# A two-block transformer on one core: the path between a batch's two head passes by halves, expert rows gathered by records, two loop tiles loaded ahead of the barrier

## The chip, the cores and the metric

The kernel runs as one program on one core of a Trainium2 chip. The metric is device time in microseconds of one execution. Three executions of the kernel before took 2960.75 to 2965.35 us, median 2962.23 us.

## The reference, cut to what matters

Four batches (B=4) of T=1024 tokens with D=256 channels go through two blocks. Each is an adaLN block: normalise, scale and shift by a modulation that comes from a condition vector, and add the sublayer's output times a gate.

```
x = x + ga * attn0(ln(x)*(1+ca)+sa)        # block 0: one head, softmax over the query axis
x = x + gb * ffn0(ln(x)*(1+cb)+sb)         # FP4-rounded SwiGLU, 256 -> 704 -> 256
h = ln(x)*(1+ca')+sa'
x = x + ga' * shaped(h)                    # 16 heads of 16: beta*softmax + alpha*Id - gamma*mean
h = ln(x)*(1+cb')+sb'
x = x + gb' * layer(h)

layer(h):  h = h + attention(ln1(h))       # 16 heads of 16, causal, with Wq, Wk, Wv, Wp
           f = ln2(h)                      # flat: [B*T, D]
           w, e = softmax(top2(f @ gate_W + gate_b))
           h + sum over the 2 chosen of 8 experts of w * (gelu(f@W1[e]+b1[e]) @ W2[e] + b2[e])
```

Block 1 thus has two passes of 16 causal heads per batch: the shaped attention and the layer's own. Between them lie a norm, a modulation, a second norm (ln1) and the projections to q, k and v.

## The kernel before, in words

**Order of the work.** The kernel's order is made by a planner before anything is built. `job(eng, name, *args, cost, after, lag)` describes one step with its engine, an estimated cost, the steps that it must follow and a lag for a transfer. Jobs stand in eight lanes (maxima, scores, products, middle, first block, last, tiles, start; `lanes_of`, L589), each in a fixed order per engine. `Flow` (L457) walks through time: for each engine it takes, of the heads of the lanes that could start within `REACH` of the earliest, the one with the longest weighted path left (`urgency`, with one of the eight `WEIGHTS` per lane), less `TURN` for a change of kind. The result is one instruction order per engine; each engine then runs its list, and waits on semaphores for what others must have done.

**Head passes.** Batch b has passes i=2b (shaped) and i=2b+1 (the layer's), each of four groups of four heads, 32 groups in all. `split_jobs` cuts q and k into three bfloat16 parts over units u of 512 columns (`split_a`, `split_b` on ScalarE, `split_d` on VectorE, `split_c` on POOL), SyncE writes them to DRAM (`split_out`, parts_d), and the job `stack` (L1039) loads both halves of a group's tokens as qs and ks. A group then has: max (TensorE L2312) and `max_out` (VectorE L2026); scores (L2342, L2346) and their exp (ScalarE L1523); products with the values (L2360), which `group_values` on POOL (L1284) has scaled; `turn_p` (L2328), `normalise` on VectorE and `norm_add` on POOL (L1310), by halves (chunks) of the tokens.

**Path between the passes** (`middle_jobs`, L234). After the last group of pass 2b: `stats3` (VectorE L1674, L1680) over all eight token tiles, one `root_c` (POOL, L1207 and L1209) for the reciprocal root, four `ln3` (L1686, L1690), a second `root_c`, `ln4` on ScalarE (L1398), the transposes `turnc` (TensorE L2147) with copies `turnc_out` into hTc (L1437), then `qk2` (L2179) with the splits, `vc` (L2188), and `stack`. Beside it run, where there is any, the first block and first norm of later batches: FFN products (L2236, L2256), FP4 rounding (`round_a`, and `round_d` on POOL, L1247), `turn2` (L2147). For batch 3 there are none.

**After the second pass** (`last_jobs`, L253): proj, `base`, ln5, the gate, `top2`, `count`, `route` (VectorE, L1895), which gives each token two places in a table of expert-sorted rows. `send` (POOL, L1335) then writes, for each of the eight token tiles and both choices, two indirect DMAs: the 128 rows of h to xs_d (L1342) and a record of 5 words (weight, token and output row) to mt_d (L1343). `pad` (L1350) writes eight tiles of zero rows behind the used ones.

**Experts** (`tile_jobs`). The sorted rows make 71 tiles of 128 rows. 24 early tiles (batches 0 to 2) are planned among the rest; then all engines pass a barrier (`batches_end`), and 47 late tiles run in a loop. A tile needs: `x_get` on SyncE (L1097, L1098: rows xg and records mt_in, from a row number of a table), w1 of its expert (`w1_in`, L1089), `xturn`, a copy xgT (L1542), `up` (L2382), gelu with midT (L1551), `down` (L2389), `yout` on VectorE (L1995; in the loop L1998), and `put` on POOL (L1354), an indirect DMA that writes yo to acc_d by the record. In the loop SyncE fetches one tile ahead, and w1 of tile i in step i. At the end acc_d is copied to the output.

The loads that a tile does in the kernel before:

```
def tile_in(row, k, slot):
    sp.dma_start(xg[:, k], xs_d[bass.ds(row, P)]).then_inc(s_xg[k], 16)
    sp.dma_start(mt_in[:, slot], mt_d[bass.ds(row, P)]).then_inc(s_xg[k], 16)
```

## Time and profile before

| | us |
|---|---|
| median of 3 executions (lowest, highest) | 2962.23 (2960.75, 2965.35) |
| the profiled execution | 2963.17 |
| its span in the trace | 2961.0 |
| TensorE (PE) busy | 2524.9, 85% |
| VectorE (DVE) busy | 1738.5, 59% |
| ScalarE (ACT) busy | 1284.0, 43% |
| GpSimd (POOL) busy | 798.1, 27% |
| mean granted clock of TensorE | 0.928 of full speed |

The profiled execution's time is for the whole program, its span the time from the first to the last instruction in the trace. A busy share says how long an engine worked, not what it waited for; the rows of the timeline add to each group of instructions, in brackets, how long the engine had been idle before it and which engine's (or queue's) instruction ended that; ahead of it stand start, busy us, engine, line, operation, output<-input, shape and count. The table by stretches has: window, its length, busy us (and instructions) of TensorE, its weight load, VectorE, ScalarE and POOL, the granted clock, the busy share of the DMA engines and GB/s. "POOLq" is a wait that an instruction on POOL's queue ended by a semaphore. The program has three stages on this core: first and second block of the four batches interleaved (to about 2333), early expert tiles among the last batch's second half (to 2582), and the loop (2598 to 2933), followed by the copy of the result.

### The profile page before, as it was taken

What the parts mean: (1) busy time and instruction counts of PE and PEld (TensorE: products, weight loads), DVE (VectorE), ACT (ScalarE), POOL (GpSimd) and SP (SyncE); (2) the same over time, 40 slices, a digit from 0 to 9 for tenths busy, and PEclk for the clock granted to TensorE, in tenths of its full rate; (3) what the DMA queues carried; (4) which work ended last, traced back from release to release, by engine and by line L of the source; (5) the groups of instructions that cost most, each with busy time, mean ns of one, the idle gap of its engine ahead of it and who ended that gap; (6) DMA issues with size and microseconds to landing.
All of it is one profiled execution on the core that took longest, in us unless ns stands there. A gap on an engine that the chain in (4) does not pass through costs nothing.

```text
span 2961.0 us, 47754 instructions
## 1 busy us (share of the span) xinstructions
PE 2524.9 (85%) x15323; PEld 1533.2 (52%) x15324; DVE 1738.5 (59%) x3352; ACT 1284.0 (43%) x2961; POOL 798.1 (27%) x906
## 2 busy tenths in 40 slices
PE   5757899788999978899999589999578899699997
PEld 2435444354444435444454354444233578589996
DVE  5457456687665688666565776777446436233332
ACT  1212445445645544365544335554345573133332
POOL 2023311243311127331020741232420014512221
PEclk8879899899999989999999799999879999899998
DMA  8000501014311103232020032232053445466665
GB/s 214 0 0 2 158 22 23 1 62 140 87 23 40 36 12 100 58 108 74 23 64 2 28 110 43 81 91 48 26 192 73 142 131 151 108 192 180 183 184 152
DMA packets 189698, 249.04 MB, mean 84 GB/s; under 512 B 51242, under 2 KB 149354, under 8 KB 189290
## 3 DMA queue, kind: packets, MB, share of 16 engines
q1 hardware_dynamic: 173758, 227.44, 26.0%
q0 software_dynamic: 15728, 18.92, 3.7%
q8 instruction: 115, 1.88, 0.3%
q14 instruction: 97, 0.79, 0.1%
HBM read 167.04 MB, written 82.67 MB: 84 GB/s over the span
## 4 chain that ended last, share of the span: by engine, by line
PE 53%; issue 16%; DVE 12%; POOLq 7%; POOL 5%; DMA 3%; DVEq 2%; ACT 2%; SPq 1%; ACTq 0%
PE ps L2382 8%; PE ps L2389 7%; PE ps L2360 7%; DVE mcol L2026 6%; PE ps L2342 5%; PE ps L2312 5%; PE ps L2179 4%; PE ps L2208 4%; PE ps L2188 2%; POOL xs_d L1342 2%; PE ps L2224 2%; POOL mt_d L1343 2%; PE ps L2236 2%; PE ps L2256 1%; PE ps L2315 1%
## 5 line engine op out<-in xcount | busy, mean ns | idle before, releaser
L1523 ACT ACTIVATE er<-ps 128x512 f32<-128x512 f32 (+3 forms) x1536 | 659.9, 494 | 575.4 <-PE ps L2346 276.6
L2026 DVE TENSOR_REDUCE mcol<-ps 128x1 f32<-128x768 f32 (+6 forms) x704 | 692.9, 1026 | 239.8 <-PE ps L2315 230.3
L2342 PE MATMUL ps<-qs,ks 99*128 99x512 bf16 (+3 forms) x1536 | 430.5, 338 | 41.7 <-ACT er L1523 21.8
L2312 PE MATMUL ps<-ks,qs 96*128 96x512 bf16 (+3 forms) x1536 | 395.8, 340 | 81.5 <-DVE mcol L2026 62.6
L2360 PE MATMUL ps<-er,vg 128*32 128x512 f32 (+3 forms) x3072 | 330.8, 509 | 17.2 <-POOLq L1287 14.4
L2382 PE MATMUL ps<-xgT,w1c 128*128 128x128 f32 x2272 | 272.2, 279 | 19.9 <-DVE yo L1995 16.0
L2382 PEld LDWEIGHTS ps<-xgT,w1c 128*128 128x128 f32 x2272 | 265.3, 195 | 22.6 <-issue 20.8
L2342 PEld LDWEIGHTS ps<-qs,ks 99*128 99x128 bf16 x1536 | 146.4, 99 | 244.4 <-ACT er L1523 137.5
L2389 PE MATMUL ps<-W2s,midT 128*128 x1136 | 259.9, 382 | 9.8 <-ACT midT L1551 4.2
L2312 PEld LDWEIGHTS ps<-ks,qs 96*128 96x128 bf16 x1536 | 124.7, 100 | 275.4 <-DVE mcol L2026 175.1
L1354 POOL DMA_INDIRECT acc_d<-yo,mt_in x71 | 109.8, 1547 | 469.4 <-DVE yo L1998 446.2
L2389 PEld LDWEIGHTS ps<-W2s,midT 128*128 128x128 f32 x1136 | 211.6, 191 | 40.3 <-issue 13.9
L2315 PE MATMUL ps<-mask_q,identb 128*128 128x128 bf16 x1024 | 217.7, 227 | 0.0
L2346 PE MATMUL ps<-mask_k,identb 128*128 128x128 bf16 x1024 | 208.6, 223 | 0.0
L1995 DVE TENSOR_TENSOR yo<-ps,b2s 128x256 f32<-128x256 f32 x71 | 30.2, 425 | 252.4 <-PE ps L2389 214.1
L2236 PE MATMUL ps<-w_gate_up,hT 128*128 128x512 f32 (+1 forms) x512 | 168.3, 482 | 5.5 <-ACT hT L1433 2.2
L1579 ACT ACTIVATE midT<-ps,b1c 128x128 f32<-128x128 f32 x376 | 107.5, 369 | 104.2 <-PE ps L2382 104.2
L2315 PEld LDWEIGHTS ps<-mask_q,identb 128*128 128x128 bf16 x1024 | 102.9, 101 | 77.4 <-issue 17.3
L2236 PEld LDWEIGHTS ps<-w_gate_up,hT 128*128 128x128 f32 x512 | 94.0, 198 | 80.8 <-issue 72.5
L2360 PEld LDWEIGHTS ps<-er,vg 128*32 128x32 f32 x3072 | 63.7, 109 | 124.7 <-issue 74.8
L2208 PE MATMUL ps<-qT,kT 128*128 128x512 f32 x256 | 120.7, 616 | 0.1
L1990 DVE SCALAR_TENSOR_TENSOR share<-gb,mt_in,share 128x256 f32<-128x256 f32 x213 | 103.2, 485 | 16.3 <-issue 0.4
(314 smaller groups left out, 3552.0 us busy)
## 6 DMA issues: line engine op xcount, KB each, us to landing
w1c<-in_W SPq DMA_DIRECT2D x71, 1024.0 KB
parts_d<-split_p SPq DMA_DIRECT2D x64, 384.0 KB, 2.6
qs<-parts_d SPq DMA_DIRECT2D x64, 384.0 KB, 5.6
ks<-parts_d SPq DMA_DIRECT2D x64, 384.0 KB, 6.9
parts_d<-split_p SPq DMA_DIRECT2D x64, 256.0 KB, 2.8
xg<-xs_d SPq DMA_DIRECT2D x71, 128.0 KB
parts_d<-split_p SPq DMA_DIRECT2D x64, 128.0 KB, 2.8
W2s<-in_W SPq DMA_DIRECT2D x8, 1024.0 KB, 10.9
```

The source lines that it names most:

```text
L1523: act.activation(er[:, piece % ER, off:], ps[:, bank, off:], ACT.Exp, scale=SCALE1).then_inc(s_read["act"], 1)
L2026: dve.reduce_max(units, part, AX.X, negate=True).then_inc(s_read["dve"], 1)
L2179: mm = pe.matmul(ps[:, bank], w[:, c, c0:c0 + P], src[:, c, half * BANK:(half + 1) * BANK], start=(c == 0), stop=(c == KC - 1))
L2208: mm = pe.matmul(ps[:, bank + half], kT[:, c, j * P:(j + 1) * P], qT[:, c, half * BANK:(half + 1) * BANK], start=(c == 0), stop=(c == KC - 1))
L2236: mm = pe.matmul(bank2(bank)[:, lo:hi], hT[:, c, t * P:(t + 1) * P], wgu[:, m, c, lo:hi], start=(c == 0), stop=(c == KC - 1))
L2312: mm = pe.matmul(part, qs[slot][0:STACK, half, hh, qt % 4 * P:(qt % 4 + 1) * P], ks[slot][0:STACK, lo // BANK, hh, 0:n], start=True, stop= ...
L2315: mm = pe.matmul(part[:, n - P:n], identb[:], mask_q[:], start=False, stop=True)
L2342: mm = pe.matmul(ps[:, bank, off:], ks[slot][0:STACK + NPART, kt // 4, hh, kt % 4 * P:(kt % 4 + 1) * P], qs[slot][0:STACK + NPART, qc, hh, ...
L2346: mm = pe.matmul(ps[:, bank, off:off + P], identb[:], mask_k[:], start=False, stop=True)
L2360: pe.matmul(ps[32 * hh:32 * hh + 32, YB, off:], vg[:, gg % 2, kt, hh], er[:, (n * HG + hh) % ER, off:], start=(kt == 0), stop=(kt == final ...
L2382: mm = pe.matmul(dst, w1c[:, k, c, rows_of], xgT[:, k, c * P:(c + 1) * P], start=(c == 0), stop=(c == KC - 1))
L2389: mm = pe.matmul(ps[:, bank, 0:D], midT[:, k, c], w[:, c], start=(c == 0), stop=(c == HC - 1))
```

## The change

Eight parts:

1. `middle_jobs` goes by halves of the tokens. `stats3`, `root_c`, two `ln3`, `root_c`, `ln4` and two `turnc` follow one another per half, with semaphores of their own per half (s_mvc, s_rstdc). `proj_out`, `root_c` and `ln5` behind the second pass do the same.
2. Units of `split_jobs` are ordered so that q and k of the first half come first (half = u//2%2, k = u%2 instead of the reverse), and `stack` is a job per half, which loads a half once its parts are in DRAM. For batch 3 the split buffers lie in x1's memory and the turned tokens in hT, so that they wait for less; `turnc_out` waits for the last score of the pass before it.
3. `send` writes the records only, 16 indirect DMAs per batch instead of 32. `rows_out` on SyncE stores the 1 MB of h once per batch in token order (rows_d).
4. A tile's rows are gathered by the record: `rec_in` (SyncE) loads mt_in, then `fetch` (POOL, an indirect DMA) reads the 128 rows of rows_d whose numbers are in it. `pad` goes: unused records point at spare rows behind the 4096, which are zero. acc_d and rows_d have 4352 rows (acc_d 8192 before), and the fills are that much shorter.
5. Records of early tiles are loaded six tiles ahead, rows four ahead, of which the buffers allow two.
6. `rec_in`, `fetch` and `w1_in` of tiles 24 and 25 (the first two of the loop) are jobs of the planner ahead of the barrier, as soon as the table (`late_tiles`) and the last sends are there.
7. In the loop SyncE loads the record two tiles ahead and POOL issues the gather (`fetch_late`) of tile i+4 in front of the put of tile i; w1 of the first two steps is not loaded again.
8. The planner's numbers change: REACH 0.08 to 0.2, TURN of TensorE 10 to 4, and all eight WEIGHTS. The whole order is made anew with them.

```
 def middle_jobs(b):
-    jobs = [job("dve", "stats3", b, half, cost=1.5 + 0.7 * half, after=[...]) for half in range(2)]
-    jobs.append(job("pool", "root_c", b, 0, cost=2.2, after=[("stats3", b, 1)]))
-    for i in range(4):
-        jobs.append(job("dve", "ln3", b, i, cost=2.6 + 0.7 * (i == 3), after=[("root_c", b, 0), ...]))
-    jobs.append(job("pool", "root_c", b, 1, cost=2.9, after=[("ln3", b, 3)]))
+    for half in range(2):
+        jobs.append(job("dve", "stats3", b, half, cost=1.9, after=[("norm_add", last, half), ...]))
+        jobs.append(job("pool", "root_c", b, 0, half, cost=2.2, after=[("stats3", b, half)]))
+        for i in (2 * half, 2 * half + 1):
+            jobs.append(job("dve", "ln3", b, i, cost=2.6 + 0.4 * (i % 2), after=[("root_c", b, 0, half), ...]))
+        jobs.append(job("pool", "root_c", b, 1, half, cost=2.9, after=[("ln3", b, 2 * half + 1)]))
+        jobs.append(job("act", "ln4", b, half, cost=1.75, after=[("root_c", b, 1, half)] + ...))
...
 def last_jobs(b):
-        jobs.append(job("pool", "send", b, t, cost=5.2, lag=2.5, after=[("route", b)]))
+        jobs.append(job("pool", "send", b, t, cost=2.6, lag=2.5, after=[("route", b)]))
-        for e in range(NE):
-            jobs.append(job("pool", "pad", e, cost=1.1, lag=2.5, after=[("late_tiles",)]))
...
-REACH = 0.08
+REACH = 0.2
-WEIGHTS = (0.8, 0.602, 1.576, 0.933, 1.25, 1.075, 0.446, 0.754)
-TURN = {"pe": 10.0, "act": 10.0}
+WEIGHTS = (1.2, 1.235, 1.492, 1.582, 1.662, 0.934, 0.322, 0.018)
+TURN = {"pe": 4.0, "act": 10.0}
...
             def send(b, t):
                 for n in range(2):
                     to = bass.IndirectOffsetOnAxis(ap=slot_i[:, n, t:t + 1], axis=0)
-                    pool.indirect_dma_start(xs_d, to, h[b % 2][:, t], None).then_inc(s_sent[b], 16)
                     pool.indirect_dma_start(mt_d, to, mt[:, t, n], None).then_inc(s_sent[b], 16)
+            def fetch_x(k, slot):
+                pool.indirect_dma_start(xg[:, k], None, rows_d,
+                    bass.IndirectOffsetOnAxis(ap=mt_in[:, slot, MW - 1:MW].bitcast(I32), axis=0)).then_inc(s_xg[k], 16)
...
+            def fetch_late(i):
+                if i >= 2:
+                    pool.wait_ge(s_tx, i - 1)
+                pool.wait_ge(s_rec[i % 8], 16 * ((EARLY + i) // 8 + 1))
+                fetch_x(i % 2, i % 8)
+            pool.wait_ge(s_rows, 16 * B)
+            for i in range(2, 4):
+                fetch_late(i)
             for i in range(LATE):
+                if i + 4 < LATE:
+                    fetch_late(i + 4)
                 put_late(i, i)
```

**Three places where the order moved.** In these rows a line number is one of the kernel that the row is from; the name before "<-" is what is written.

*POOL around batch 2's sends and batch 3's last group of the shaped pass.* Before (L1342 and L1343 sends, L1310 norm_add, L1284 the values of group 27, L1207 and L1209 root_c):

```order
L1342 DMA xs_d<-h,slot_i 33920x256
L1343 DMA mt_d<-mt,slot_i 33920x5
L1310 TENSOR_TENSOR x<-x,tx 128x4x64
L1284 TENSOR_TENSOR vg<-h_,mod_g 128x4x16 x8
L1342 DMA xs_d<-h,slot_i 33920x256
L1343 DMA mt_d<-mt,slot_i 33920x5
L1342 DMA xs_d<-h,slot_i 33920x256
L1343 DMA mt_d<-mt,slot_i 33920x5
L1310 TENSOR_TENSOR x<-x,tx 128x4x64 x2
L1207 TENSOR_TENSOR rstd<-mv,eps 128x8
L1209 TENSOR_TENSOR rstd<-rstd,mhalf 128x8
L1207 TENSOR_TENSOR rstd<-mv,eps 128x8
```

With the change (L1337 the values of group 27, L1363 norm_add, L1395 sends, L1259 to L1266 root_c):

```order
L1337 TENSOR_TENSOR vg<-h_,mod_g 128x4x16 x8
L1363 TENSOR_TENSOR x<-x,tx 128x4x64
L1395 DMA mt_d<-mt,slot_i 33920x5 x2
L1259 TENSOR_TENSOR rstd<-mv,eps 128x4
L1261 TENSOR_TENSOR rstd<-rstd,mhalf 128x4
L1395 DMA mt_d<-mt,slot_i 33920x5 x6
L1259 TENSOR_TENSOR rstd<-mv,eps 128x4
L1261 TENSOR_TENSOR rstd<-rstd,mhalf 128x4
L1264 TENSOR_TENSOR shift<-mv,rstd 128x4
L1266 TENSOR_TENSOR shift<-zero,shift 128x4
L1363 TENSOR_TENSOR x<-x,tx 128x4x64
```

The values of the last group stood behind most of the sends and stand ahead of all of them now; the sends stand between the steps of root_c for the two halves.

*TensorE behind batch 2's shaped pass, from its last turn_p.* Before (L2328 turn_p, L2147 with h_50 the transposes turn2 of the first block's batch 3, L2236 its FFN products, L2147 with v turnc, L2179 qk2), the FFN rows between being more of the same:

```order
L2328 MATMUL ps<-ident,yT 128x128 x4
L2147 MATMUL ps<-ident,h_50 128x128 x16
L2236 MATMUL ps<-w_gate_up,hT 128x512 x2
L2236 MATMUL ps<-w_gate_up,hT 128x192 x2
...
L2147 MATMUL ps<-ident,v 128x128 x16
L2179 MATMUL ps<-hTc,w_qkv 128x512 x8
L2246 MATMUL ps<-ident,hid_q 128x128 x5
```

With the change (L2414 turn_p, L2457 and L2458 count of the router, L2233 with v turnc and with h_50 turn2, L2265 qk2, L2274 vc):

```order
L2414 MATMUL ps<-ident,yT 128x128 x4
L2457 MATMUL ps<-v,upto 128x64
L2458 MATMUL ps<-v,ones 128x64
L2233 MATMUL ps<-ident,v 128x128 x16
L2265 MATMUL ps<-hTc,w_qkv 128x512 x8
L2233 MATMUL ps<-ident,h_50 128x128 x8
L2265 MATMUL ps<-hTc,w_qkv 128x512 x6
L2233 MATMUL ps<-ident,h_50 128x128 x8
L2265 MATMUL ps<-hTc,w_qkv 128x512 x2
L2274 MATMUL ps<-w_qkv,hTc 128x256 x8
L2322 MATMUL ps<-w_gate_up,hT 128x512 x2
L2322 MATMUL ps<-w_gate_up,hT 128x192 x2
```

turn2 and six pairs of FFN fills stood ahead of turnc; now turnc and the first eight qk2 matmuls come first, and the FFN products behind vc.

*POOL at the barrier.* Before (L1343 the last send's records, L1348 the zero rows, L1350 pads, L1354 puts):

```order
L1342 DMA xs_d<-h_,slot_i 33920x256
L1343 DMA mt_d<-mt,slot_i 33920x5
L1348 MEMSET zrow 128x256
L1350 DMA xs_d<-zrow,v 33920x256
L1354 DMA acc_d<-yo,mt_in 8192x256
L1350 DMA xs_d<-zrow,v 33920x256 x3
...
L1354 DMA acc_d<-yo,mt_in 8192x256 x53
```

With the change (L1398 gathers, L1395 sends, L1412 puts), in part:

```order
L1398 DMA xg<-rows_d,mt_in 128x256
L1395 DMA mt_d<-mt,slot_i 33920x5 x8
L1412 DMA acc_d<-yo,mt_in 4352x256
L1395 DMA mt_d<-mt,slot_i 33920x5 x2
L1398 DMA xg<-rows_d,mt_in 128x256
L1412 DMA acc_d<-yo,mt_in 4352x256
L1395 DMA mt_d<-mt,slot_i 33920x5 x2
L1398 DMA xg<-rows_d,mt_in 128x256
...
L1395 DMA mt_d<-mt,slot_i 33920x5 x2
L1412 DMA acc_d<-yo,mt_in 4352x256 x3
L1398 DMA xg<-rows_d,mt_in 128x256
```

All sends and then the pads stood in one piece with no put among them, but for the last few pads; now the records of the last batch are spread over puts and gathers of the early tiles.

## Rows read from the trace of the kernel before

**Rows 1.** Page part 1: busy us, share of the span, instructions.

```profile
PE 2524.9 (85%) x15323; PEld 1533.2 (52%) x15324; DVE 1738.5 (59%) x3352; ACT 1284.0 (43%) x2961; POOL 798.1 (27%) x906
```

**Rows 2.** Busy time by stretches (columns in the text above).

```profile
2132.00:2155.00 23.00, 0.46 (x4) 0.29 (x3) 13.44 (x49) 2.33 (x5) 4.85 (x7) 0.53 0.00 0
...
2333.00:2497.00 164.00, 159.03 (x1101) 135.78 (x1100) 68.83 (x216) 97.40 (x227) 35.38 (x25) 0.98 0.47 136
...
2582.00:2598.00 16.00, 1.71 (x6) 0.97 (x7) 3.00 (x8) 0.75 (x2) 1.54 (x1) 0.56 0.42 120
2598.00:2933.00 335.00, 335.00 (x2316) 314.23 (x2316) 123.37 (x315) 123.23 (x418) 69.29 (x45) 1.00 0.66 179
```

**Rows 3.** TensorE in order of time, around batch 1's and batch 2's paths.

```profile
1104.85 1.97 PE L2147 MATMUL ps<-ident,h 128*128 128x128 f32 x8 [10.70 <-POOLq L1247]
...
1130.91 1.97 PE L2147 MATMUL ps<-ident,v 128*128 128x128 f32 x8 [6.32 <-ACTq L1420]
...
1653.67 1.97 PE L2147 MATMUL ps<-ident,h 128*128 128x128 f32 x8 [14.88 <-POOLq L1247]
1668.15 1.97 PE L2147 MATMUL ps<-ident,h 128*128 128x128 f32 x8 [12.52 <-POOLq L1247]
```

**Rows 4.** POOL in order of time, after batch 2's sends.

```profile
2104.23 2.25 POOL L1284 TENSOR_TENSOR vg<-h_,mod_g 128x64 f32<-128x64 f32 x8 [2.24 <-issue]
```

**Rows 5.** TensorE in order of time, around batch 3's path.

```profile
2106.59 3.14 PE L2360 MATMUL ps<-er,vg 128*32 128x512 f32 x16 [8.34 <-POOLq L1287]
...
2154.71 1.97 PE L2147 MATMUL ps<-ident,v 128*128 128x128 f32 x8 [22.54 <-ACTq L1420]
...
2184.90 0.29 PE L2312 MATMUL ps<-ks,qs 96*128 96x128 bf16 x1 [4.26 <-DMA ks<-parts_d]
```

**Rows 6.** VectorE, POOL and ScalarE in order of time, batch 3's path.

```profile
2134.11 1.41 DVE L1674 BATCH_NORM_STATS2 st<-x 128x6 f32<-128x256 f32 x4 [0.94 <-POOLq L1311]
2135.58 0.81 DVE L1680 BATCH_NORM_AGGREGATE mv<-st 128x2 f32<-128x6 f32 x8
2138.62 0.88 DVE L1686 SCALAR_TENSOR_TENSOR h_<-x,mv,mod_c 128x256 f32<-128x256 f32 x2 [2.23 <-POOLq L1210]
...
2149.80 0.20 POOL L1207 TENSOR_TENSOR rstd<-mv,eps 128x8 f32<-128x8 f32 x1 [11.26 <-DVEq L1681]
...
2152.56 4.25 ACT L1398 ACTIVATE v<-h_,shift,rstd 128x256 f32<-128x256 f32 x8 [21.10 <-POOLq L1215]
```

**Rows 7.** POOL in order of time, from the last sends to the first put.

```profile
2497.31 1.04 POOL L1342 DMA_INDIRECT xs_d<-h_,slot_i  x1 [2.87 <-DVEq L1895]
...
2537.03 0.96 POOL L1343 DMA_INDIRECT mt_d<-mt,slot_i  x1 [0.30 <-issue]
...
2542.98 0.96 POOL L1350 DMA_INDIRECT xs_d<-zrow,v  x1 [4.66 <-issue]
2544.25 1.61 POOL L1354 DMA_INDIRECT acc_d<-yo,mt_in  x1 [0.30 <-issue]
```

**Rows 8.** Waits of TensorE, 2497 to 2582: total us, times, longest.

```profile
PE ps L2382 <- DVE yo L1995: 16.0, 2, 13.4
PE ps L2389 <- ACT midT L1551: 3.1, 2, 1.6
PE ps L2389 <- ACT xgT L1542: 2.8, 1, 2.8
```

**Rows 9.** TensorE in order of time, last early and first late tile.

```profile
2574.44 7.17 PE L2389 MATMUL ps<-W2s,midT 128*128 x32 [0.37 <-issue]
...
2597.64 5.44 PE L2382 MATMUL ps<-xgT,w1c 128*128 128x128 f32 x32 [3.81 <-DMA w1c<-in_W]
```

**Rows 10.** SyncE's queue in order of time, at the barrier.

```profile
2589.25 0.34 SPq L1097 DMA_DIRECT2D xg<-xs_d  x1
```

**Rows 11.** POOL in order of time, in the loop.

```profile
2706.01 1.54 POOL L1354 DMA_INDIRECT acc_d<-yo,mt_in  x1 [5.71 <-DVE yo L1998]
```

**Rows 12.** The line of the sends, L1342: transfer time, all its issues.

```profile
DMA to landing us min/median/max: 2.4/2.6/7.8
```

More of the change, by code:

```diff
@@ L318, in gain @@
     def gain(j):
-        jobs.append(job("dve", "gain", j, cost=2.1, after=[("x_get", j), ("consts_in",)] + [("yout", j - 2)] * (j > 1)))
+        jobs.append(job("dve", "gain", j, cost=2.1, after=[("fetch", j), ("consts_in",)] + [("yout", j - 2)] * (j > 1)))
+    for j in range(6):
+        get(j)
     for j in range(2):
-        get(j)
+        fetch(j)
         turn(j)
         weights(j)
+        columns(j)
+    fetch(2)
+    fetch(3)
     up(0)
@@ L327, in tile_jobs @@
     for j in range(EARLY):
+        if j + 6 < EARLY:
+            get(j + 6)
+        if j + 4 < EARLY:
+            fetch(j + 4)
         if j + 2 < EARLY:
+            turn(j + 2)
+            columns(j + 2)
+        else:
             get(j + 2)
-            turn(j + 2)
-            weights(j + 2)
+            fetch(j + 2)
+        weights(j + 2)
         if j + 1 < EARLY:
@@ L351, in maxima_jobs @@
             cols = (qt + 1) * P * len(heads)
-            jobs.append(job("pe", "max", gg, half, n, cost=cols / 2300 + 0.06 * len(heads), after=[("stack", gg)],
+            jobs.append(job("pe", "max", gg, half, n, cost=cols / 2300 + 0.06 * len(heads), after=[("stack", gg, half)],
                             kind="bf16", banks="wide" if cols > BANK else "max"))
@@ L899, in build @@
         s_sent = [sem(f"rows{b}_sent") for b in range(B)]
-        s_pad = sem("rows_padded")
+        s_rows = sem("rows_stored")
+        s_rec = [sem(f"record{n}_in") for n in range(8)]
         s_xg = [sem("x0_in"), sem("x1_in")]
@@ L1697, in stats1 @@
                 if half:
-                    moments(0)
+                    moments(0, range(TT), s_mv)
             def max0(n, j):
```

286 lines of the change are left out of this document (166 added, 120 removed).

## Prediction, made before the changed kernel ran

> **What bounds the kernel now.** I read the page's busy shares first: TensorE is busy for 2524.9 us of the 2961.0 us span, no other engine for more than 59% [rows 1]. The question for every part of the change is therefore which of TensorE's 436 idle microseconds it takes away, and whether it puts new ones in. The table by stretches comes next [rows 2]. The late loop (2598 to 2933) is busy to the last microsecond, and 2333 to 2497 nearly so; nothing there can be won. The 23 us from 2132 to 2155 hold 0.46 us of TensorE work, the 16 us from 2582 to 2598 hold 1.71. The order of time of TensorE alone then shows where the other long waits stand, and who ended them [rows 3, 5, 9].
>
> The profiled execution took 2963.17 us, 2.2 us more than its span and 0.9 us more than the median of 2962.23. I make the sum against the 2963.17 and take the 0.9 off at the end. A measurement of this kernel can tell about 0.2% (6 us) from no change.
>
> **Path between the head passes, batch 3.** Nothing else is left for TensorE there. The last heads are normalised and added just before 2134.1; then come stats3, root_c, four ln3, root_c, ln4, and the transposes start at 2154.71 [rows 5, 6]. ln4 ends at 2156.8, 22.7 us after the stats began. By halves, the second half needs 1.4 + 0.4 us of stats, 2.2 for root_c, two of the four ln3 with their moments (5.5, half of the 11.2 us from the first ln3 to the second root_c), 2.7 for the second root_c, and half of the 4.25 us of ln4: 14.3 us. But POOL's new order puts sends between these steps. A record takes 1.27 us: 32 issues fill 2497.3 to 2538.0 [rows 7]. Three sends (two records each, 7.6 us) stand before the last norm_add, 2.6 us more than it can spare; one before root_c, 1 us; three more beside the 5.5 us of ln3, 2.1 us. So 14.3 becomes 20, and the transposes come 2.7 us sooner, not 8.4. The eight qk2 and the four vc stay in one block. After them TensorE waited 4.26 us for the stack DMA; that goes, since the first half's parts are stored early and have their own stack. I take 6 us for both (2.7 + 4.3, less one more copy, some 0.7).
>
> **Sends of batch 2.** values(27) stood behind seven of eight sends on POOL [rows 4]; TensorE waited 8.34 us for it [rows 5]. The new order has values(27) ahead of the first send. I take 8. Together 14 us for this place; bounds 5 (sends in front of root_c eat the rest) and 21 (they hide: 8.4 + 4.3 + 8.3).
>
> **Batches 1 and 2.** TensorE waits 10.70 + 6.32 us around batch 1's path, 14.88 + 12.52 around batch 2's [rows 3]. Those four ended on POOL's round_d or on ln4, and POOL issued 32 records in both places; now 16 each, 20 us less of POOL's time. For batch 1 the new order gives TensorE five FFN products between the two halves of turnc and takes turn2 into the last head group: I take 12 of 17. For batch 2 it does the reverse: turnc and qk2 now stand ahead of all of turn2 and FFN. The path by halves still needs more than the 20 us worked out for batch 3 (DVE also carries ln2, round_a and route), and TensorE now has nothing beside it; the FFN work that it did there comes later. I take 4 of 27. Batch 0 has no wait of this size around its path: nothing. Together 16; bounds -5 (the FFN work pushed back makes the later head groups late) and 44 (all four waits gone).
>
> **The last sends.** From 2497 POOL does nothing but 32 records and then 8 pads of 0.96 us, and the first put comes at 2544.25 [rows 7]. yout needs the put two tiles before, so TensorE waited 16.0 us for yo, and 3.1 + 2.8 for ScalarE's midT and xgT [rows 8], 21.9 in all. Now 16 records remain, no pads, and they stand in pieces between puts and fetches. POOL's work per tile is one put (1.54), one fetch (0.96 by the send's row) and 0.3 of issue each, 3.1 us, in a tile time of 7.25 (1.54 + 5.71 idle, [rows 11]); 20 us of records spread over four to five tiles fit. I take 18, since DVE's route and late_tiles stay in front of yout. Bounds 8 and 22.
>
> **The barrier.** TensorE's last early work ended at 2581.6 and the first up began at 2597.64 [rows 9]: SyncE passed the barrier just before 2589.25 [rows 10], fetched rows, records and w1 (3.81 us of the wait is w1 alone). With tiles 24 and 25 loaded, only a tile's two transposes (0.5 us, by the 1.97 us of eight in rows 3) and a copy stand behind the barrier: up at about 2590.7. 7 us; bounds 5 and 8. Tile 26 is fetched after it: record 2.5 us, gather 1 + 2.6 (both by the sends' rows), done at about 2595.6, when up(0) ends (5.44 us in rows 9, against half of 7.25 in the loop: the engine had been idle, and the granted clock of that stretch is 0.56, near the 1.2 GHz level). No wait.
>
> **What is added.** 71 gathers on POOL. In the loop they stand behind a put that leaves POOL idle for 5.71 us per tile [rows 11]; a gather is issued about two tiles (14.5 us) before its transpose, and the nearest rows land in 2.6 us, 7.8 at worst [rows 12]. Nothing, as long as that slack stands. Before tile 0 there is one hop more (record, then gather) and w1_in(0) stands behind six records instead of one pair: 2 us; bounds 0 and 5. Shorter fills, the rows_out DMA of 1 MB per batch and the gone xs_d writes run beside other work: nothing, bounds -2 and +2.
>
> **Sum.** 14 + 16 + 18 + 7 - 2 = 53 us. 2963.2 - 53 = 2910; less 0.9: **2909 us**. The bounds added give gains of 5 - 5 + 8 + 5 - 5 - 2 = 6 and 21 + 44 + 22 + 8 + 2 = 97; that all stand on one side is unlikely.
>
> **Rivals.**
> - *Middles give nothing.* The head groups after each path are nearly full of TensorE work, so work pushed back there costs what the path won; only the end, the barrier and the wait for values stay: 18 + 7 + 8 - 2 = 31, 2931 us. For it: batch 2's order. Against: batch 3 has no work to push back. Chance 0.18.
> - *All waits go.* With POOL free of 64 records and 8 pads, TensorE's waits around the paths go nearly whole: 21 + 44 + 22 + 7 - 2 = 92 us: 2870. Against: the waits of rows 3 ended on steps that DVE feeds, and DVE still carries all its work there. Chance 0.12.
> - *The gather starves the loop* (slower). Each of 47 loop tiles now waits for two dependent transfers, the second from POOL's queue. Every microsecond by which x comes later than TensorE wants it costs 47. It outweighs the 53 from 1.2 us per tile on; at 2 us the time is 2909 + 94 = 3003. For it: sends landed after up to 7.8 us, and w1 keeps the DMA engines 66% busy [rows 2]. Against: even 7.8 fits into 14.5. Chance 0.08. On this the Trainium skill's page "DMA: Bandwidth & Descriptors", section "SWDGE vs HWDGE vs iDMA", speaks against the change: descriptors made by GpSimd are set up more slowly than those of SyncE's hardware path and can be held up by VectorE's use of SBUF. By that rule the gathers would stretch wherever VectorE works; in this trace a put in the loop still takes 1.54 us beside a VectorE that is 37% busy there, so the rule shows no price here yet.
> - *The new order loses it elsewhere* (no change). The weights of the planner changed as well, so all head groups are interleaved anew, and ten tiles now stand before the second half of group 31's scores: 2960. Chance 0.04.
>
> **How the numbers follow.** My forecast has 0.58. Faster is 0.58 + 0.18 + 0.12 = 0.88, same 0.04, slower 0.08. The range reaches from beside the second rival to past the first, 2872 to 2945, and leaves out half of the case in which all waits go, the slower one and no change: about 0.18 (0.06 + 0.08 + 0.04).
>
> **What would show it.** Right: the loop's 47 tiles still 7.25 us apart; up of tile 24 within 10 us of the last down before the barrier; no TensorE wait over 5 us between the last sends and the barrier; first max of group 28 right behind vc; no wait for values(27); TensorE idle about 383 us instead of 436. Wrong: waits of TensorE for xg in the loop, or a gap before batch 2's or 3's turnc as long as before with the FFN work missing beside it.

## The result, and the profile after

The changed kernel takes **2943.1 us** (median of 5, 2942.0 to 2948.7) against 2962.2 before: ratio 0.9938, 95% interval 0.9924 to 0.9953. The interval leaves out 1, so it is faster, but by 19 us (0.6%) where the prediction had 53. 2943.1 lies in the stated range, near its upper end.

Page part 1 of the changed kernel (answers to [rows 1]):

```profile
PE 2524.9 (86%) x15323; PEld 1534.6 (52%) x15324; DVE 1743.8 (59%) x3350; ACT 1275.7 (43%) x2957; POOL 812.8 (28%) x936
```

TensorE works exactly as long as before, 2524.9 us; all 19.5 us between the spans (2961.0 and 2941.5) are idle time of TensorE, 436.1 us before and 416.6 now; the prediction had 383. The table cuts both executions at the same events: the end of the last turn_p of each pass, the end of the last early down, the first up behind the barrier, the last down. Each number is the stretch's length less TensorE's busy time in it (from the table by stretches).

| TensorE idle, us | before | after | difference | forecast |
|---|---|---|---|---|
| batch 0, both passes | 174.2 | 177.5 | +3.3 | 0 |
| batches 1 and 2, both passes | 119.8 | 133.0 | +13.2 | -16 |
| batch 3, shaped pass (wait for values) | 27.0 | 12.1 | -14.9 | -8 |
| batch 3, path, second pass, early tiles | 79.1 | 64.1 | -15.0 | -6 - 18 |
| barrier and loop | 14.7 | 8.9 | -5.8 | -7 + 2 |
| tail | 21.3 | 21.1 | -0.2 | 0 |

From batch 3 on, TensorE's idle time fell by 35.9 us where the forecast has 37; in batches 0 to 2 it rose. What grew there is a wait that hardly existed before. The waits of the first head product (line, waited for, total us, times, longest), whole program, before:

```profile
PE ps L2312 <- DMA ks<-parts_d: 12.2, 6, 5.1
```

and after:

```profile
PE ps L2398 <- DMA ks<-parts_d: 44.8, 22, 3.5
```

TensorE now waits 44.8 us in 22 places for the stack loads, 12.2 us in 6 before. In batches 1 and 2 alone it is 22.5 us against 1.7, summed over their four stretches (9.2 and 9.4 of it in the two second passes). One of the 22, first SyncE's queue, then TensorE:

```profile
1819.20 0.51 SPq L1094 DMA_DIRECT2D qs<-parts_d  x1
1819.75 0.48 SPq L1094 DMA_DIRECT2D ks<-parts_d  x1
```

```profile
1821.69 0.22 PE L2432 MATMUL ps<-mask_k,identb 128*128 128x128 bf16 x1
1824.99 0.23 PE L2398 MATMUL ps<-ks,qs 96*128 96x128 bf16 x1 [3.08 <-DMA ks<-parts_d]
```

SyncE issues the load of ks at 1819.75. It issues this pair right behind three writes of mrow (qs<-mrow, the last ends at 1819.09), although the scores of the group two before had freed the slot at 1806.4. TensorE has its order from the planner, and the order puts the group's first max right behind work that ends at 1821.91. The load lands 5.2 us after its issue. TensorE goes through its list in order, so it stands still for 3.08 us, although an FFN product (L2322, at 1825.57) stands only eight instructions further on. All 22 waits are of this kind: they are for the load of a group's first half, which SyncE issued 0.1 to 0.2 us behind a write of mrow, and which landed 5.4 to 6.7 us after the issue of its qs. Whether an earlier place in SyncE's order would remove them was not tried. Page part 6 shows the load itself (median us from issue to landing last), before and after:

```profile
qs<-parts_d SPq DMA_DIRECT2D x64, 384.0 KB, 5.6
ks<-parts_d SPq DMA_DIRECT2D x64, 384.0 KB, 6.9
```

```profile
qs<-parts_d SPq DMA_DIRECT2D x64, 384.0 KB, 4.5
ks<-parts_d SPq DMA_DIRECT2D x64, 384.0 KB, 5.6
```

The transfers did not get slower: 6.9 us became 5.6. What changed is what the planner believes. Before, one job loaded both halves: cost 1.9 plus lag 4.6, ready after 6.5, beside a measured 6.9. Now each half is a job with cost 0.95 and lag 3.6, ready after 4.55, beside a measured 5.6 and the 0.5 us of the issue ahead of it: some 1.5 us short.

The path of batch 3 on TensorE, turn_p and qk2 of the kernel before (the view ends within qk2):

```profile
2131.52 0.66 PE L2328 MATMUL ps<-ident,yT 128*128 128x128 f32 x4 [0.78 <-ACT yT L1532]
...
2158.65 6.93 PE L2179 MATMUL ps<-hTc,w_qkv 128*128 128x512 f32 x13
```

and the changed kernel's, from turn_p on (answers to [rows 5]):

```profile
2134.36 0.66 PE L2414 MATMUL ps<-ident,yT 128*128 128x128 f32 x4 [0.78 <-ACT yT L1617]
2144.07 1.97 PE L2233 MATMUL ps<-ident,v 128*128 128x128 f32 x8 [9.04 <-ACTq L1489]
2162.03 1.97 PE L2233 MATMUL ps<-ident,v 128*128 128x128 f32 x8 [15.99 <-ACTq L1489]
2163.79 15.32 PE L2265 MATMUL ps<-hT,w_qkv 128*128 128x512 f32 x32
2178.95 7.07 PE L2274 MATMUL ps<-w_qkv,hT 128*128 128x256 f32 x32
...
2191.56 0.39 PE L2398 MATMUL ps<-ks,qs 96*128 96x256 bf16 x1 [5.08 <-ACT v L1493]
```

From the end of turn_p (start plus duration) to the start of qk2 it is 28.8 us; before it was 26.5. By halves the path became longer. The 4.26 us for the stack are gone, but the second fill of the first half's maxima waits 5.08 us for a bank: vc_out stands on ScalarE behind all splits, and the last two splits stood behind a max on VectorE. Up to that fill TensorE's waits sum to 30.1 us (9.04 + 15.99 + 5.08), before to 27.9 (22.54 + 0.21 + 4.26 + 0.88): the path lost some 2 us. Two things hold the halves back. VectorE (answers to [rows 6]) writes the table of the early tiles ahead of the first ln3, and does the last norm of the heads only after two ln3:

```profile
2126.20 0.21 DVE L1999 TENSOR_TENSOR v<-run_n,reg 128x8 f32<-128x8 f32 x1
...
2133.03 0.18 DVE L2031 TENSOR_SCALAR row_i<-v 128x24 int32<-128x24 f32 x1
2133.43 0.91 DVE L1775 SCALAR_TENSOR_TENSOR h_<-x,mv,mod_c 128x256 f32<-128x256 f32 x2 [0.22 <-issue]
...
2139.25 0.26 DVE L2136 RECIPROCAL rinv<-ps 128x16 f32<-128x16 f32 x1
```

The table takes from 2126.2 to 2133.2, 4.2 us longer than POOL needs for the root that ln3 waits for (2129.06). The second half's heads were turned at 2135.0; VectorE took them up at 2139.25. In the kernel before, the table was done by 2075.5, 59 us ahead of the path. And POOL still sends records when the moments of the second half are ready, at 2154.1:

```profile
2149.18 1.04 POOL L1395 DMA_INDIRECT mt_d<-mt,slot_i  x1 [0.83 <-issue]
...
2155.57 0.96 POOL L1395 DMA_INDIRECT mt_d<-mt,slot_i  x1 [0.30 <-issue]
2156.56 0.21 POOL L1259 TENSOR_TENSOR rstd<-mv,eps 128x4 f32<-128x4 f32 x1
2158.06 1.04 POOL L1261 TENSOR_TENSOR rstd<-rstd,mhalf 128x4 f32<-128x4 f32 x1 [1.29 <-issue]
```

In batch 2 the first pair of turnc waited for ln4, and ln4 for the router of batch 1 (`route`, VectorE), whose scratch lies in v:

```profile
1658.72 2.07 ACT L1467 ACTIVATE v<-h,shift,rstd 128x256 f32<-128x256 f32 x4 [16.75 <-DVEq L1983]
```

```profile
1660.87 1.97 PE L2233 MATMUL ps<-ident,v 128*128 128x128 f32 x8 [17.91 <-ACTq L1489]
1670.42 1.97 PE L2233 MATMUL ps<-ident,v 128*128 128x128 f32 x8 [7.59 <-ACTq L1489]
...
1705.19 1.42 PE L2274 MATMUL ps<-w_qkv,hTc 128*128 128x256 f32 x4 [4.05 <-ACTq L1593]
```

17.9 + 7.6 us ahead of turnc, where [rows 3] has 14.9 + 12.5, and 4.1 ahead of vc (3.3 before). In batch 1 the 10.7 + 6.3 us of [rows 3] shrank to 1.7 us for all of L2233. The barrier went as forecast: last early down, transposes of tiles 24 and 25, up:

```profile
2561.62 7.17 PE L2475 MATMUL ps<-W2s,midT 128*128 x32 [0.51 <-issue]
2576.46 1.12 PE L2462 MATMUL ps<-ident,xg 128*128 128x128 f32 x4 [7.67 <-POOLq L982]
2577.66 4.77 PE L2468 MATMUL ps<-xgT,w1c 128*128 128x128 f32 x32
```

up starts 8.9 us after the last down ended, 16.0 before [rows 9]. In the loop POOL now has a gather behind each put, and 4.4 us left (before: [rows 11]):

```profile
2701.23 1.59 POOL L1412 DMA_INDIRECT acc_d<-yo,mt_in  x1 [4.37 <-DVE yo L2084]
2703.13 0.99 POOL L1398 DMA_INDIRECT xg<-rows_d,mt_in  x1 [0.30 <-issue]
```

```profile
DMA to landing us min/median/max: 2.7/4.0/6.0
```

The last line is for the gathers: they land after 4.0 us and 6.0 at most, and TensorE's steady tiles are 7.25 us apart as before. TensorE waits for gathered rows once in the loop, 1.14 us at its third tile.

### The profile page after: what moved, and what is told of

Its sections match the earlier page's. It is cut to its first block, busy times and chain, and to the rows that moved or that the text cites. A ratio compares the mean times of both kernels' runs of the same rounds, so it can differ in the third digit from the quotient of the medians.

```text
span 2941.5 us, 47676 instructions
## 1 busy us (share of the span) xinstructions
PE 2524.9 (86%) x15323; PEld 1534.6 (52%) x15324; DVE 1743.8 (59%) x3350; ACT 1275.7 (43%) x2957; POOL 812.8 (28%) x936
## 3 DMA queue, kind: packets, MB, share of 16 engines
q1 hardware_dynamic: 156806, 219.58, 24.7%
## 4 chain that ended last, share of the span: by engine, by line
PE 50%; issue 15%; DVE 11%; DMA 8%; POOLq 7%; SPq 3%; POOL 2%; DVEq 2%; ACT 1%; ACTq 0%
PE ps L2398 7%; PE ps L2446 6%; PE ps L2468 6%; PE ps L2428 6%; PE ps L2475 6%; DVE mcol L2112 5%; PE ps L2265 4%; DMA ks<-parts_d 4%; PE ps L2294 3%; DMA acc_d<-yo,mt_in 3%; PE ps L2310 2%; PE ps L2274 2%; PE ps L2401 2%; POOL mt_d L1395 2%; PE ps L2322 1%
## 5 line engine op out<-in xcount | busy, mean ns | idle before, releaser
L2398 PE MATMUL ps<-ks,qs 96*128 96x512 bf16 (+3 forms) x1536 | 408.2, 347 | 116.2 <-DVE mcol L2112 53.7
L2428 PE MATMUL ps<-qs,ks 99*128 99x512 bf16 (+3 forms) x1536 | 439.9, 342 | 32.7 <-ACT er L1608 14.8
L2401 PE MATMUL ps<-mask_q,identb 128*128 128x128 bf16 x1024 | 225.7, 234 | 0.0
L1412 POOL DMA_INDIRECT acc_d<-yo,mt_in x71 | 113.1, 1593 | 320.5 <-DVE yo L2084 313.7
L2322 PE MATMUL ps<-w_gate_up,hT 128*128 128x512 f32 (+1 forms) x512 | 170.5, 482 | 14.1 <-ACT silu_g L1558 7.4
L2081 DVE TENSOR_TENSOR yo<-ps,b2s 128x256 f32<-128x256 f32 x71 | 30.1, 425 | 230.5 <-PE ps L2475 224.7
L2322 PEld LDWEIGHTS ps<-w_gate_up,hT 128*128 128x128 f32 x512 | 92.7, 196 | 93.7 <-issue 77.3
```

Source lines behind the costliest of these rows:

```text
L2322: mm = pe.matmul(bank2(bank)[:, lo:hi], hT[:, c, t * P:(t + 1) * P], wgu[:, m, c, lo:hi], start=(c == 0), stop=(c == KC - 1))
L2398: mm = pe.matmul(part, qs[slot][0:STACK, half, hh, qt % 4 * P:(qt % 4 + 1) * P], ks[slot][0:STACK, lo // BANK, hh, 0:n], start=True, stop= ...
L2401: mm = pe.matmul(part[:, n - P:n], identb[:], mask_q[:], start=False, stop=True)
L2428: mm = pe.matmul(ps[:, bank, off:], ks[slot][0:STACK + NPART, kt // 4, hh, kt % 4 * P:(kt % 4 + 1) * P], qs[slot][0:STACK + NPART, qc, hh, ...
```

## The experiments

The first four runs were made to tell two theories apart: POOL's sends or VectorE's order hold the halves back (S, D), or the planner's new numbers gave the gain away (A). The table of waits above then gave the third, L: the planner's lag for the half stack is too short. Ratios are to the kernel before, measured with each group of runs; the change has 0.9938. Where one profile is compared with another, some us are scatter: up to the end of batch 2's second pass the change and runs 4, 6 and 7 have the same order, and reach it at 1979.6, 1984.6, 1975.0 and 1976.6.

**1. The numbers of before in the change.**

```
-REACH = 0.2
+REACH = 0.08
-WEIGHTS = (1.2, 1.235, 1.492, 1.582, 1.662, 0.934, 0.322, 0.018); TURN pe 4.0
+WEIGHTS = (0.8, 0.602, 1.576, 0.933, 1.25, 1.075, 0.446, 0.754); TURN pe 10.0
```

> The changed kernel with the planner's numbers of before (REACH, WEIGHTS, TURN); all jobs stay those of the change. Theory A, the new numbers threw away what the halves won (they put turnc ahead of turn2 and the FFN work in batch 2, and sends between the steps of batch 3): TensorE's idle time behind batch 2's and batch 3's shaped passes falls, total 2925 to 2935 us, faster than the change's 2943. Theory B, the new numbers were fitted to the new jobs and carry part of the 19 us: 2950 to 2960. Rival C, the order matters little: 2940 to 2946.

3000.1 us, ratio 1.0118 (1.0101 to 1.0135). None of the three had that: 57 us above the change. TensorE's idle time did fall in two places (batch 2's second pass 54.1 instead of 64.0, batch 1's 29.4 instead of 35.2), but rose by 8 to 11 us in each of batch 0's passes and in the shaped passes of batches 1, 2 and 3: 445.7 us in all instead of 416.6. The other 21 us are the same matmuls, busy for 2546.2 us instead of 2524.9. With the old numbers the change's jobs are thus some 35 us slower than the kernel before.

**2. The new numbers in the kernel before** (the reverse edit).

> The kernel before with the change's planner numbers and nothing else. Theory A (the numbers as such cost time): 2970 to 2985, and idle time added in the first pass of batch 1 as in the change (12 us there). Theory B (they are good for these jobs too): 2945 to 2960. If the idle time of batch 1's shaped pass does not rise, the 12 us there come from the new jobs, not from the numbers.

3001.8 us, ratio 1.0125 (1.0108 to 1.0142), worse than either theory had. Crossed, both lose more than the whole change gains, so neither set of numbers can be used to judge the other's jobs. Idle in batch 1's shaped pass did not rise (5.1 us, 11.6 in the kernel before).

**3. No preload.**

```
-        else:
-            get(j + 2)
-            fetch(j + 2)
-        weights(j + 2)
+            weights(j + 2)        # within "if j + 2 < EARLY"
...
+            x_next(0, 0)
+            x_next(1, 1)
             steps(sp, sp_step)
```

> The changed kernel, but records, rows and w1 of tiles 24 and 25 are loaded behind the barrier, as in the kernel before. If the preload is worth the 7 us of the prediction: TensorE idle between the last early down and tile 24's up rises from 8.9 us to 16 to 19 (the gather needs a record first, one hop more than before), total 2950 to 2953. If the loads were hidden anyway: no change, 2943.

2958.6 us, ratio 0.9967 (0.9954 to 0.9979); TensorE at the barrier:

```profile
2571.66 3.83 PE L2473 MATMUL ps<-W2s,midT 128*128 x17
2589.26 0.66 PE L2460 MATMUL ps<-ident,xg 128*128 128x128 f32 x2 [13.77 <-DMA xg<-rows_d,mt_in]
2592.70 0.69 PE L2460 MATMUL ps<-ident,xg 128*128 128x128 f32 x2 [2.78 <-DMA xg<-rows_d,mt_in]
```

Idle at the barrier is 16.5 us, 7.8 in the change. The preload is worth 8.7 us of idle time there, 0.3% of the ratio: the term of 7 was about right. By the medians the run is 15.5 us slower, more than the 7 to 10 expected; in its profile 8.6 of them stand ahead of the end of batch 3's shaped pass (2143.6 instead of 2135.0), far from the barrier.

**4. Sends behind the path of batch 3.**

```
+move("pool", [("send", (2, t)) for t in range(TT)], ("values", (28,)))
```

(`move` takes jobs out of one engine's finished order and puts them behind another; all other engines stay as they are.)

> The changed kernel with one edit to POOL's order: batch 2's 16 record sends stand behind the values of group 28 instead of between the steps of batch 3's path; every other engine's order is as it was. Theory S (the sends on POOL are what eats the halves): root_c of the second half starts when its moments are ready, each root_c loses the issue time ahead of it, the second pair of turnc comes 5 to 6 us earlier after the last turn_p (27.0 us now), total 2937 to 2939. Theory D (VectorE's order does: the tile table of 4.3 us ahead of the first ln3, and the last norm behind two ln3): second turnc comes at most 3 us earlier, total 2940 to 2943.

TensorE and POOL:

```profile
2141.28 0.65 PE L2425 MATMUL ps<-ident,yT 128*128 128x128 f32 x4 [0.78 <-ACT yT L1628]
2148.84 1.97 PE L2244 MATMUL ps<-ident,v 128*128 128x128 f32 x8 [6.90 <-ACTq L1500]
2161.06 1.97 PE L2244 MATMUL ps<-ident,v 128*128 128x128 f32 x8 [10.25 <-ACTq L1500]
```

```profile
2156.78 0.20 POOL L1270 TENSOR_TENSOR rstd<-mv,eps 128x4 f32<-128x4 f32 x1 [5.86 <-DVEq L1777]
2157.13 1.01 POOL L1272 TENSOR_TENSOR rstd<-rstd,mhalf 128x4 f32<-128x4 f32 x1
```

The second pair starts 19.1 us after turn_p's end, 27.0 in the change. That is 7.9 us, where the expectation had 5 to 6. Part of it is that the second operation of root_c starts 1.20 and 1.29 us behind the first when sends stand just ahead (the 1.29 us of "issue" at 2158.06 above), and 0.15 us behind it here. The stretch from turn_p to the last early down is 425.4 us instead of 433.8, so theory S holds in its place. The total misses it: 2943.1 us where 2937 to 2939 was expected, ratio 0.9922 (0.9905 to 0.9938), whose interval overlaps the change's.

**5. The lag of the stack.**

```
-        jobs.append(job("sp", "stack", gg, half, cost=0.95, lag=3.6, after=ready))
+        jobs.append(job("sp", "stack", gg, half, cost=0.95, lag=5.6, after=ready))
```

> The changed kernel with one number of the planner's job for the half stack load: lag 5.6 us (what the trace shows from issue to landing of ks) instead of 3.6. All other numbers as in the change. In the change's trace TensorE waits 44.8 us in 22 places for ks<-parts_d (12.2 in 6 before); the planner's own end of the last early tile is 2516 where the chip has 2569. Theory L (the half stack is planned too short, so each group's first max stands about 2 to 3 us too early in TensorE's order): the waits for ks fall to 15 us or less, and the chip comes within 25 us of the planner's end, which is 2563 with this lag: last early tile at 2575 to 2588, total 2950 to 2962, since the change's numbers were fitted to the short lag. Rival (the load is late for another reason, the queue or the parts): waits for ks stay over 30 us.

```profile
PE ps L2398 <- DMA ks<-parts_d: 4.6, 7, 1.2
```

The waits fall from 44.8 us to 4.6, which decides for theory L. The chip ends the last early tile at 2560.7, the planner at 2563: it had missed by 52 us, now by 2. The total, 2929.3 us, ratio 0.9872 (0.9853 to 0.9890), is 20 us better than the change by the ratios (14 by the medians); I had expected it slower, 2950 to 2962, having added 12 to 25 us of error that the planner no longer made. Not all 40 us arrive: in the new order TensorE waits 21.0 us in one place of batch 1 with the router's count, for top2.

**6. Sends and table out of the way**, the table's scratch in h0:

```
+move("pool", [("send", (2, t)) for t in range(TT)], ("values", (28,)))
+move("dve", [("early_tiles", ())], ("ln3", (3, 3)))
...
+            def early_tiles():
+                dve.wait_ge(s_rows, 16 * (B - 1))
+                dve.wait_ge(s_bout, 16 * (B - 1))
+                tt.__dict__.update(tables(h0))
```

> Batch 2's sends behind the values of group 28 as in the run before, and the table of the early tiles (early_tiles, VectorE) behind the last ln3 of batch 3, its scratch in h0's memory instead of v's, so that ln4 need not wait for it. Order of all else as in the change. The table takes 4.3 us ahead of the first ln3. Theory D (VectorE's order holds the halves back): the first turnc comes right after turn_p or some 2.5 us behind the present place less 4, the second turnc 16 to 17 us after turn_p's end (27.0 in the change, 19.1 with the sends moved), total 2 to 4 us under the run with the sends moved. Rival: no further gain.

```profile
2132.29 0.66 PE L2445 MATMUL ps<-ident,yT 128*128 128x128 f32 x4 [0.78 <-ACT yT L1644]
2135.66 1.97 PE L2264 MATMUL ps<-ident,v 128*128 128x128 f32 x8 [2.72 <-ACTq L1516]
2148.62 1.97 PE L2264 MATMUL ps<-ident,v 128*128 128x128 f32 x8 [10.99 <-ACTq L1516]
...
2178.69 0.39 PE L2429 MATMUL ps<-ks,qs 96*128 96x256 bf16 x1 [5.08 <-ACT v L1520]
```

The first pair now starts 2.7 us after turn_p, the second 15.7. The whole path of before had its pairs 22.5 and 24.7 us after turn_p, so the second half comes 9 us sooner, what the halves were to give undisturbed (8.4). Ratio 0.9913 (0.9890 to 0.9937), 2937.9 us; in the total the last step is within the noise of the ratio.

**7. And the first max behind the last splits.**

```
+move("dve", [("max_out", (28, 0, 0))], ("split_d", (7, 7)))
```

> As the run with sends and table moved, and max_out(28,0,0) on VectorE behind the last split_d of batch 3 instead of ahead of the last two. In the change VectorE waits 4.5 us there for a max that stands behind vc on TensorE, the last two splits and then vc_out wait behind it, and TensorE waits 5.1 us for a bank. If that is the chain: TensorE's wait of 5.1 us falls under 2, total 2 to 4 us less again. Rival: the bank is freed by vc_out, which stands behind all splits on ScalarE anyway, and the wait only falls to 3.

```profile
2176.39 0.28 PE L2430 MATMUL ps<-ks,qs 96*128 96x256 bf16 x1 [2.86 <-ACT v L1521]
...
2194.43 0.61 PE L2460 MATMUL ps<-qs,ks 99*128 99x512 bf16 x1 [4.40 <-DMA qs<-mrow]
```

The bank's wait falls from 5.08 to 2.86 us, as the rival had it, and a wait of 4.40 us for qs<-mrow stands behind it, which had been hidden. Ratio 0.9912 (0.9893 to 0.9930): nothing gained.

**8. Lag 5.6, and WEIGHTS fitted to it** by the planner's own end.

```
+        ... "stack" ... lag=5.6
-WEIGHTS = (1.2, 1.235, 1.492, 1.582, 1.662, 0.934, 0.322, 0.018)
+WEIGHTS = (1.2, 1.306, 1.405, 1.315, 1.662, 1.305, 0.245, 0.014)
```

> The changed kernel with the stack lag of 5.6 us and WEIGHTS chosen anew for it by the planner's own end: 2517.6 for the last early tile, as the change had with the short lag (2516.4). Theory L: the jobs of the change are worth what the prediction hoped once the planner's costs are true; chip within 25 us of the planner: last early tile at 2530 to 2543, total 2905 to 2918. Rival N (the planner misses by 50 us with any lag, the lag is not the cause): 2935 to 2945.

```profile
PE ps L2398 <- DMA ks<-parts_d: 11.0, 11, 2.9
```

**2885.6 us, ratio 0.9734** (0.9713 to 0.9754), 79 us under before, 58 under the change, and better than theory L had (2905 to 2918). The planner says 2517.6 for the last early tile, the chip 2509.9. The change had the same planned end (2516.4) and reached 2568.8: with the short lag the planner counts on time that does not exist. The search did not make that error. Run 1, with the short lag and numbers never fitted to it, is planned to end its last early tile at 2570.9 and ends it at 2619.1, a miss of 48 us beside the change's 52.

**9. Control: the kernel before, with numbers searched the same way.**

```
-WEIGHTS = (0.8, 0.602, 1.576, 0.933, 1.25, 1.075, 0.446, 0.754); TURN pe 10.0
+WEIGHTS = (0.668, 0.685, 1.24, 0.91, 1.133, 1.659, 0.166, 0.777); TURN pe 2.0
```

> The kernel before with WEIGHTS and TURN chosen anew by the planner's own end, with as large a search as for the corrected change: the planner ends the last early tile at 2529.9 instead of 2569.1. This is the control: how much of the 79 us of the corrected change is only a better search. Theory J (the jobs of the change carry most): the old jobs reach 2922 to 2930 (planner's end plus the 12 us it misses by, plus 380). Rival S (the search carries it): 2890 to 2905, beside the corrected change. Rival O (numbers fitted to the planner do not carry over to the chip): 2950 or more.

2909.3 us, ratio 0.9805 (0.9786 to 0.9825). Between J and S: of the 79 us some 56 are search, and 21 to 24 us (by ratios or medians) are what the change's jobs are worth when both sides are fitted, each by one search. TensorE's idle time is 392.7 us here and 373.8 in run 8. The 18.9 us between them are 12.0 in batch 3's shaped pass and 6.1 at the barrier; batch 0 is 6.4 worse in run 8, batches 1 and 2 are 4.1 better, and batch 3 from its path to the last early down 3.5. The old jobs with fitted numbers also lose the 8.8 us wait for the values and 7 of the 16.0 us for yo without any of the change's jobs.

**10. The path whole again**, with lag 5.6 and fitted WEIGHTS:

```
-    for half in range(2):
-        stats3(half); root_c(0, half); ln3(2*half), ln3(2*half+1); root_c(1, half); ln4(half); turnc ...
+    stats3(0), stats3(1); root_c(0, 0..1); ln3(0..3); root_c(1, 0..1); ln4(0..1); turnc(0..3)
```

> The corrected change (stack lag 5.6) with the path between the passes taken whole again: statistics, roots, ln3 and ln4 of all eight tiles, as before, stack by halves and everything else as in the change; WEIGHTS chosen anew (planner's end 2550.9; with halves 2517.6). Theory H (the halves carry the middle of the gain): last early tile at 2545 to 2560, total 2920 to 2932, 35 to 45 us above the corrected change's 2885.6. Rival: the planner's difference does not show on the chip, 2890 to 2905.

```profile
2119.04 1.97 PE L2237 MATMUL ps<-ident,v 128*128 128x128 f32 x8 [22.27 <-ACTq L1493]
```

Batch 3's wait ahead of turnc is back at 22.3 us (before: 22.54). 2908.3 us, ratio 0.9807 (0.9779 to 0.9835): 23 us above run 8. The halves are worth some 23 us here, two thirds of the planner's 33 and well under my 35 to 45. That also leaves little for the other parts together, though the preload alone showed 8.7 us in run 3: between orders that were searched apart, differences of 10 us are not to be read. The total lies between the two expectations, above the rival's 2905 and under theory H's 2920.

**11. A second gather per loop tile.**

```
+                if i >= 4:
+                    pool.wait_ge(s_extra[i % 2], 16 * (i // 2 - 1))
+                pool.indirect_dma_start(v[:, i % 4], None, rows_d, ...).then_inc(s_extra[i % 2], 16)
                 fetch_x(i % 2, i % 8)
```

> The changed kernel, with a second gather of the same rows into unused memory ahead of each gather of the loop from its third tile on (45 more indirect DMAs on POOL and twice the gathered bytes). Tests the slower rival of the prediction, that the gather starves the loop. By the change's trace POOL is idle for 4.4 us of each 7.25 us tile and a gather costs it 1.3; landing 4.0 us against 14.5 us of lead. If the slack is as large as it looks: tiles still 7.25 us apart, total 2943 to 2945. If the gather is near the limit: each of 45 tiles longer by 0.3 us or more, 2957 or above.

```profile
2701.83 1.61 POOL L1413 DMA_INDIRECT acc_d<-yo,mt_in  x1 [3.08 <-DVE yo L2091]
2703.75 0.98 POOL L1442 DMA_INDIRECT v<-rows_d,mt_in  x1 [0.30 <-issue]
2705.04 0.97 POOL L1399 DMA_INDIRECT xg<-rows_d,mt_in  x1 [0.30 <-issue]
2709.09 1.61 POOL L1413 DMA_INDIRECT acc_d<-yo,mt_in  x1 [3.08 <-DVE yo L2091]
```

Puts are 7.26 us apart, as in the change (2701.23, then 2708.49), no wait of TensorE in the loop's steady part, POOL still idle for 3.1 us per tile; 2947.5 us, ratio 0.9945 (0.9924 to 0.9965), the change's own within the interval, though the median lies over the 2943 to 2945 expected. The gather does not starve the loop, nor would two.

**12. Lag, sends, table and fitted numbers together**, now as jobs of the planner:

```
-        jobs.append(job("pool", "send", b, t, cost=2.6, lag=2.5, after=[("route", b)]))
+        jobs.append(job("pool", "send", b, t, cost=2.6, lag=2.5,
+                        after=[("route", b)] + [("values", GROUPS * (2 * b + 3))] * (b + 1 < B)))
-        jobs.append(job("dve", "early_tiles", cost=3.5, after=[("route", b)]))
+        jobs.append(job("dve", "early_tiles", cost=5.3, after=[..., ("ln3", B - 1, 3)]))
...
+WEIGHTS = (1.2, 1.332, 1.405, 1.054, 1.662, 2.059, 0.132, 0.01); TURN pe 6.0; REACH = 0.08
```

> The corrected change with, in the planner's jobs, the sends behind the first values of the next batch's second pass, the table of the early tiles behind the last ln3 with scratch in h0 (cost 5.3 as measured), and WEIGHTS chosen anew: planner's end 2513.2 against 2517.6. If the two moves are worth on this order what they were on the change's (8 to 11 us of the path of batch 3): total 2875 to 2883. Rival: the path of batch 3 shortens but the order around it changes as much: 2883 to 2890.

```profile
PE 2501.6 (88%) x15323; PEld 1522.2 (53%) x15324; DVE 1740.4 (61%) x3350; ACT 1290.7 (45%) x2969; POOL 809.1 (28%) x936
```

**2859.5 us, ratio 0.9653** (0.9627 to 0.9679): 106 us under before, 84 under the change, more than expected. Waits for ks are 4.8 us, TensorE idle 355 us. How much of the last 26 us is the two moves and how much a luckier search was not separated. The planner has 2513.2 for the last early tile, the chip 2483.8: it now errs by 29 us the other way, and by 22 in run 10 (planned 2550.9, chip 2528.7). Its end is a rough guide, not a forecast to a few us.

## Why the prediction was right or wrong

- **The values of batch 3's last group** (8 us): right. The waits for them, 8.8 us in two places, are gone. The stretch gained 14.9 us because waits for VectorE went too (4.8 to 0.2 at L2322, 2.8 at L2147), while 4.3 us for ks came; the term did not have those. Run 9 loses the values' wait by its order alone.
- **The barrier** (7): right; 16.0 became 8.9 us, and taking the preload out cost 8.7 of idle time (run 3).
- **The last sends** (18): the mechanism right, the size a little high. From the first of the last sends on, the 21.9 us of waits became 6.8 (3.10 for yo, 1.42 for midT, 2.25 for xg), 15 us, and none is over 5 us, as forecast. A new wait of 5.41 us for yo stands just ahead of them, at 2483.8.
- **Gathers in the loop** (0): right, but for one wait of 1.14 us; run 11 shows the margin. The rule of the Trainium skill (page "DMA: Bandwidth & Descriptors", section "SWDGE vs HWDGE vs iDMA") that VectorE, in one of its modes, can hold such descriptors up shows here, if at all, in the landing: 4.0 us by the median against 2.6 for the sends [rows 12], beside w1 and a busy VectorE; the issue on POOL stayed at 0.98 us. The trace cannot tell the rule from contention with w1.
- **Path of batch 3** (6): wrong, it cost some 2. The step "three sends stand before the last norm_add" looked at POOL alone. The sends' share was about right (5.7 in the sum, 7.9 by run 4), but VectorE's table ahead of ln3 and the norm behind two ln3 were not in it. The kernel before had its table 59 us ahead of the path; in the change batch 2's router ends only at 2124, and the table and the sends fall into the path. Run 6 moves both away and gets the second pair 15.7 us after turn_p; the undisturbed half's 14.3, counted from the statistics, make 16.2 from there.
- **Batches 1 and 2** (16): wrong, idle time rose by 13.2, and this is 29 of the 34 us between 53 and 19. The waits ahead of turnc and turn2 did as forecast: 44.4 us became 27.2, 17 less where I had 16 (batch 1 lost 15.3 of 17.0; batch 2 kept 25.5 of 27.4, since ln4 waited for the router). What the sum did not have are 20.8 us of new waits for ks and, in batch 1's shaped pass, 11.5 us of waits for max_out on VectorE (3.6 to 9.4) and for mrow (0 to 5.7). The cause of those 11.5 was not tested.
- **"After them TensorE waited 4.26 us for the stack DMA; that goes"**: the failed step, and with it the term of 16. I took the stack by halves as a thing of one place, won once, and put it at nothing everywhere else. It is a job of all 32 groups, with a lag that the diff shows changed from 4.6 to 3.6, and I costed neither. The wait went in that place, and for the whole program it rose from 12.2 us in 6 places to 44.8 in 22. How much time that is, run 5 shows: the lag alone takes 40 us of these waits away and gains 14 to 20 us, so they are not the whole 34.
- **The new numbers of the planner** stood in a rival of 0.04, as a disturbance. Runs 1, 2 and 9 show that they move the total by 35 to 60 us, more than any part of the change.
- **The signs named**: the loop's 7.25 us, up of tile 24 (8.9 us), the last sends, the first max right behind vc and the missing wait for values came true; idle time of 383 us did not (416.6). The sign of being wrong also came: TensorE's waits ahead of turnc are 25.5 us in batch 2 and 25.0 in batch 3, about as long as before.

What stays open is the rest of the miss. Even with the lag put right and both kernels fitted, the change's jobs gave 21 to 24 us (runs 8 and 9), under half of 53. The sum took each wait of one order as time to be won; run 9 shows that another order of the old jobs wins some of the same waits.

The rival "middles give nothing" (2931) was nearest: it had 31 us from batch 3's values, the last sends and the barrier. These stretches gained 36 us of idle time, batch 3's path included, and the middle, batches 0 to 2, was not nothing but a loss of 16.5. That the total still fell into the range is in part luck: the numbers that the sum put at nothing carried it (run 1).

## What to carry to other kernels

When a planner makes the order, its costs are part of the kernel: compare the planner's own end with the chip's before and after, and look for the wait that recurs once per group, since 2 us in 22 places outweighs a stall of 14. Here the changed kernel and run 1, with the lag 1.5 us short, ended their early tiles 52 and 48 us behind the plan; the kernels with a lag near the measured one (before, runs 5, 8, 9, 10, 12) ended them between 12 us behind and 29 us ahead of it. Judge two orders only when both have fitted numbers: here crossed numbers cost 57 us, and fitted ones showed the change to be worth 21 to 24. And a sum over waits has to go through every job that the diff touches, in every place where it runs, those with a changed cost or lag first.
